# The last pair's steps written out per engine, with SwiGLU in gate and up halves

## The edit

The loops of `last` keep their form for steps 0 to 7. From step 8 on, the order of each of the four engines is written out call by call. The functions of smoothing, quantising, clipping, transposing and of the gate and up products now take one half (gate or up) at a time. The multiplication to probabilities of steps 10 to 15 and the clamp of the inner product move from VectorE to GpSimd, the product of two scales moves to ScalarE. The down products alternate between two banks, and from tile 3 on the up product goes to a bank of its own. The exponentials of a step wait for the probabilities of the step before.

```diff
-        TQ, GU, TI, DN = QB, KV, TB, QB[1]
+        TQ, TI = QB, TB
+        DN = (SB_, PB2[:, 0, :])
+        UP = (KV[:, INNER:2 * INNER], PB2[:, 1, 0:INNER])
+        GATE = KV[:, 0:INNER]
+        JOINT = 3
         LAST = PAIRS - 1
-        STATS, SMOOTH, GATE, INTER, DOWN = range(10, 15)
-        STEPS = DOWN + TILES
-
-        def ffn_tile(n, stage):
-
-            return n - stage if 0 <= n - stage < TILES else None
+        base = SLOTS * LAST
+
+
+        def up_bank(t):
+
+            return UP[t >= JOINT]
...
+            def probabilities(N):
+
+                pool.wait_ge(s_rz, N + 1)
+                pool.wait_ge(s_t, N - 1)
+                nc.gpsimd.tensor_tensor(p_sb[:, N % 2, :, :], e_sb[:, :, :],
+                                        rz[:, :].unsqueeze(2).broadcast_to([P, 4, S]), ALU.mult).then_inc(s_p, 1)
+
+            def smooth(t, h):
                 pool.wait_ge(s_xb, t + 1)
                 if t >= 2:
-                    pool.wait_ge(s_ft, t - 1)
+                    pool.wait_ge(s_ft, 2 * (t - 2) + h + 1)
                 else:
                     pool.wait_ge(s_flo, t + 1)
-                for n in range(2):
-                    nc.gpsimd.tensor_tensor(xs[t % 2][:, n, :], xb[:, :], inv_gu[n], ALU.mult).then_inc(s_xs, 1)
-
-            def clip(t):
-                pool.wait_ge(s_qm, 2 * t + 2)
-                nc.gpsimd.tensor_scalar(xs[t % 2], xs[t % 2], ROUND + QMAX, ROUND - QMAX, ALU.min, ALU.max)\
-                  .then_inc(s_clip, 1)
+                nc.gpsimd.tensor_tensor(xs[t % 2][:, h, :], xb[:, :], inv_gu[h], ALU.mult).then_inc(s_xs, 1)
+
+            def clip(t, h):
+                pool.wait_ge(s_qm, 2 * t + h + 1)
+                nc.gpsimd.tensor_scalar(xs[t % 2][:, h, :], xs[t % 2][:, h, :], ROUND + QMAX, ROUND - QMAX,
+                                        ALU.min, ALU.max).then_inc(s_clip, 1)
+
+            def inner_clamp(t):
+                pool.wait_ge(s_prod, t + 1)
+                nc.gpsimd.tensor_scalar(ib[:, :], prod, SWIGLU_LIMIT, -SWIGLU_LIMIT, ALU.min, ALU.max)\
+                  .then_inc(s_ib, 1)
...
             def last():
-                for n in range(STEPS):
-                    if (t := ffn_tile(n, SMOOTH)) is not None:
-                        smooth(t)
-                    if n < 12:
-                        rotate(q_job(LAST, n), q_dst(n // 4 + 1, n % 4))
-                    if n in K_SLOTS and n < 12:
+                for n in range(8):
+                    rotate(q_job(LAST, n), q_dst(n // 4 + 1, n % 4))
+                    if n in K_SLOTS:
                         rotate(q_job(LAST, n) + 1, k_dst((K_SLOTS.index(n) + 1) % 2))
                     for r, (kind, m, slot) in enumerate(OWN):
                         if slot == n:
                             split(PIECES * LAST, len(NEXT) + r, 1, kind, m)
-                    if n == 7:
-                        fold_rows()
-                    if n in (8, 9):
-                        fold_gate_up(n - 8)
-                    if n == 10:
-                        weight_rest(0, wgu[1][0], wgu_raw[0], wgu[0][0])
-                    if n == 11:
-                        for k in range(IC):
-                            fold_down(k)
-                    if n == 12:
-                        for k in range(IC):
-                            weight_rest(2 + k, wd[1][k], wd_raw[k], wd[0][k])
-                    if (t := ffn_tile(n, INTER)) is not None:
-                        inner_clip(t)
-                    if (t := ffn_tile(n, SMOOTH)) is not None:
-                        clip(t)
-                    if (t := ffn_tile(n, GATE)) is not None:
-                        inner_smooth(t)
-                    if (t := ffn_tile(n, STATS)) is not None:
-                        inverse_deviation(nc, pool, c, s_var, s_rstd, t, t + 1, 3 + t)
-                    if n == 10:
-                        weight_rest(1, wgu[1][1], wgu_raw[1], wgu[0][1])
+                fold_rows()
+                fold_gate_up(0)
+                fold_gate_up(1)
+                rotate(q_job(LAST, 8), q_dst(3, 0))
+                gate_up_rest(0)
+                fold_down(0)
+                rotate(q_job(LAST, 9), q_dst(3, 1))
+                down_rest(0)
+                gate_up_rest(1)
+                probabilities(base + 10)
+                rotate(q_job(LAST, 9) + 1, k_dst(1))
+                fold_down(1)
+                rotate(q_job(LAST, 10), q_dst(3, 2))
+                down_rest(1)
+                probabilities(base + 11)
+                inverse_deviation(nc, pool, c, s_var, s_rstd, 0, 0 + 1, 3 + 0)
+                smooth(0, 0)
+                smooth(0, 1)
+                rotate(q_job(LAST, 11), q_dst(3, 3))
+                inverse_deviation(nc, pool, c, s_var, s_rstd, 1, 1 + 1, 3 + 1)
...
+                inner_clamp(0)
+                inner_smooth(0)
+                clip(2, 0)
+                clip(2, 1)
+                inverse_deviation(nc, pool, c, s_var, s_rstd, 4, 4 + 1, 3 + 4)
+                smooth(4, 0)
+                inner_clip(0)
+                smooth(4, 1)
+                inverse_deviation(nc, pool, c, s_var, s_rstd, 5, 5 + 1, 3 + 5)
+                clip(3, 0)
+                inner_clamp(1)
...
+                inner_clip(5)
+                inner_clamp(6)
+                inner_smooth(6)
+                inner_clip(6)
+                inner_clamp(7)
+                inner_smooth(7)
+                inner_clip(7)
 
...
                 act.wait_ge(s_max, N + 1)
+                if N > base + 10:
+                    act.wait_ge(s_p, N)
...
+            def scale_product(t):
                 p = t % 2
-                for n in range(2):
-                    nc.scalar.activation(xs[p][:, n, :], xs[p][:, n, :], ACT.Identity, bias=magic[:, 0:1],
-                                         scale=rs[:, p, n:n + 1]).then_inc(s_qm, 1)
-
-            def to_stationary(t):
-                act.wait_ge(s_ft, t + 1)
+                act.wait_ge(s_rs, t + 1)
+                if t >= 2:
+                    act.wait_ge(s_prod, t - 1)
+                nc.scalar.activation(sc_gu[:, p:p + 1], sc[:, p, 0:1], ACT.Identity, scale=sc[:, p, 1:2])\
+                  .then_inc(s_scgu, 1)
+
+            def to_stationary(t, h):
+                act.wait_ge(s_ft, 2 * t + h + 1)
                 if t:
-                    act.wait_ge(s_gu, t)
-                for n in range(2):
-                    nc.scalar.activation(q_t[:, n, :, :], TQ[n][:, :].rearrange("p (k t) -> p k t", k=KC),
-                                         ACT.Copy, bias=-ROUND).then_inc(s_qt, 1)
+                    act.wait_ge(s_gu, 2 * t - 1 + h)
+                nc.scalar.activation(q_t[:, h, :, :], TQ[h][:, :].rearrange("p (k t) -> p k t", k=KC),
+                                     ACT.Copy, bias=-ROUND).then_inc(s_qt, 1)
 
             def gate(t):
-                act.wait_ge(s_gu, t + 1)
+
+                act.wait_ge(s_gu, 2 * t + 2 if t < JOINT else 2 * t + 1)
                 if t:
                     act.wait_ge(s_prod, t)
                 else:
                     act.wait_ge(s_rot, q_job(LAST, 11) + 1)
-                nc.scalar.activation(th, GU[:, 0:INNER], ACT.Tanh, scale=sc[:, t % 2, 0:1]).then_inc(s_th, 1)
+                nc.scalar.activation(th, GATE, ACT.Tanh, scale=sc[:, t % 2, 0:1]).then_inc(s_th, 1)
...
+                exps(base + 12)
+                scale_product(0)
+                quantise(0, 0)
+                quantise(0, 1)
+                round_ot(base + 11)
+                round_pt(base + 12)
+                to_stationary(0, 0)
+                exps(base + 13)
+                quantise(1, 0)
+                scale_product(1)
+                round_ot(base + 12)
+                quantise(1, 1)
+                to_stationary(0, 1)
+                exps(base + 14)
+                round_pt(base + 13)
+                round_ot(base + 13)
+                exps(base + 15)
...
-            def inner(t):
+
+            def gate_product(t):
                 dve.wait_ge(s_th, t + 1)
-                nc.vector.scalar_tensor_tensor(out=th, in0=th, scalar=1.0, in1=GU[:, 0:INNER],
+                nc.vector.scalar_tensor_tensor(out=th, in0=th, scalar=1.0, in1=GATE,
                                                op0=ALU.add, op1=ALU.mult).then_inc(s_m, 1)
+
+            def product(t):
                 dve.wait_ge(s_m, t + 1)
                 dve.wait_ge(s_scgu, t + 1)
-                nc.vector.scalar_tensor_tensor(out=prod, in0=GU[:, INNER:2 * INNER], scalar=sc_gu[:, t % 2:t % 2 + 1],
+                dve.wait_ge(s_gu, 2 * t + 2)
+                if t:
+                    dve.wait_ge(s_ib, t)
+                nc.vector.scalar_tensor_tensor(out=prod, in0=up_bank(t), scalar=sc_gu[:, t % 2:t % 2 + 1],
                                                in1=th, op0=ALU.mult, op1=ALU.mult).then_inc(s_prod, 1)
-                dve.wait_ge(s_prod, t + 1)
-                if t:
-                    dve.wait_ge(s_xi, t)
```

(328 more changed lines are left out.)

244 lines of the change are left out of this document (175 added, 69 removed).

## The computation

```python
n = layernorm(x)
q, k = rope(n @ wq), rope(ctx @ wk)            # 32 query heads, 8 key/value heads of 128
v = ctx @ wv
attn = softmax(q @ k.T / sqrt(128) + mask)
x = x + tanh(g_xattn[1]) * ((attn @ v) @ wo)

n = layernorm(x).astype(bfloat16)
def quant(y, inv):                             # per row, 8-bit steps held in float
    y = y * inv
    s = maximum(max(abs(y)) / 127, 1e-8)
    return clip(round(y / s), -127, 127), s
qg, sg = quant(n, inv_gate); qu, su = quant(n, inv_up)
gate = (qg @ w_gate.T) * sg * s_wgate          # 512 -> 256
up   = (qu @ w_up.T) * su * s_wup              # 512 -> 256
inter = clip(silu(gate) * up, -10, 10).astype(bfloat16)
qi, si = quant(inter, inv_inter)
x = x + tanh(g_ffn[1]) * (qi @ w_down.T) * si * s_wdown   # 256 -> 512
```

## Baseline

| what | value |
| --- | --- |
| median of three runs | 840.76 us (840.5 to 844.48) |
| the profiled execution: its own time, its span | 842.73 us, 840.9 us |
| granted TensorE clock, mean of the span | 0.973 |
| TensorE busy (matmul) | 772.4 us, 92% |
| VectorE busy | 658.5 us, 78% |
| ScalarE busy | 352.2 us, 42% |
| GpSimd busy | 381.1 us, 45% |

### One profiled run, no edit

One profiled execution on the slowest core, in us unless ns is written; L12 is line 12 of the kernel. 1 busy time (PEld: TensorE's weight loads), 2 busy tenths in 40 slices (PEclk: granted clock), 3 DMA queues, 4 the chain that ended last, 5 costly groups with the idle time before them and its releaser, 6 DMA issues.

```text
span 840.9 us, 12571 instructions
## 1 busy us (share of the span) xinstructions
PE 772.4 (92%) x4276; PEld 612.2 (73%) x4276; DVE 658.5 (78%) x1230; ACT 352.2 (42%) x1064; POOL 381.1 (45%) x324
## 2 busy tenths in 40 slices
PE   2899998888989999999999999999999999969975
PEld 1566565777767788887878888877888888758754
DVE  5689888887988877768788777787877777798972
ACT  2687776221233333333343333434333243236641
POOL 2778787415363433324253332434423333386541
PEclk9999999997999999999999999999999999988995
DMA  8301140101021111011020100102101020100010
GB/s 248 116 26 50 25 106 1 39 0 51 1 76 51 38 38 51 26 38 39 26 64 26 51 26 26 49 28 64 38 26 38 25 89 16 51 16 1 27 37 37
DMA packets 37460, 37.43 MB, mean 45 GB/s; under 512 B 2912, under 2 KB 27232, under 8 KB 37408
## 3 DMA queue, kind: packets, MB, share of 16 engines
q1 hardware_dynamic: 35184, 32.81, 13.2%
q10 hardware_dynamic: 2224, 3.94, 1.5%
HBM read 34.64 MB, written 2.10 MB: 44 GB/s over the span
## 4 chain that ended last, share of the span: by engine, by line
PE 61%; DVE 7%; POOL 4%; issue 3%; ACT 2%; POOLq 0%; DVEq 0%
PE SB L1596 6%; PE QB L1476 6%; PE QB L1478 6%; PE QB L1477 6%; PE ROW L1477 6%; PE ROW L1476 6%; PE ROW L1478 6%; PE KV L1476 4%; PE PB L1569 3%; PE KV L1478 3%; PE KV L1477 3%; DVE rope_b L1242 2%; PE KV L1660 2%; PE TB L1539 2%; POOL dense L974 1%
## 5 line engine op out<-in xcount | busy, mean ns | idle before, releaser
L974 POOL TENSOR_TENSOR dense<-rope_a,rope_b 128x512 f32<-128x512 f32 x62 | 79.3, 1279 | 167.4 <-DVE rope_b L1242 167.4
L1108 ACT ACTIVATE ot_hi<-PB 128x512 fp32r<-128x512 f32 x64 | 38.3, 598 | 197.1 <-PE PB L1569 197.0
L1099 ACT ACTIVATE e_sb<-masked,nmax 128x64 f32<-128x64 f32 x256 | 86.1, 337 | 59.3 <-DVE nmax L1271 58.9
L1476 PE MATMUL QB<-xT_hi,wq_lo 128*128 128x512 f32 x256 | 106.4, 416 | 0.0
L1477 PE MATMUL ROW<-wo_lo,ot_hi 128*128 128x512 f32 x256 | 101.7, 397 | 0.0
L1476 PE MATMUL ROW<-wo_hi,ot_lo 128*128 128x512 f32 x256 | 101.3, 396 | 0.0
L1478 PE MATMUL ROW<-wo_hi,ot_hi 128*128 128x512 f32 x256 | 101.0, 395 | 0.0
L1478 PE MATMUL QB<-xT_hi,wq_hi 128*128 128x512 f32 x256 | 101.0, 394 | 0.0
L1477 PE MATMUL QB<-xT_lo,wq_hi 128*128 128x512 f32 x256 | 100.9, 394 | 0.0
L1239 DVE TENSOR_TENSOR rope_a<-QB,rope 128x512 f32<-128x512 f32 x62 | 42.8, 691 | 71.8 <-PE QB L1478 71.3
L1280 DVE TENSOR_TENSOR p_sb<-e_sb,rz 128x256 f32<-128x256 f32 x64 | 86.8, 1356 | 2.2
(11 more groups left out here) (200 smaller groups left out, 1902.1 us busy)
## 6 DMA issues: line engine op xcount, KB each, us to landing
raw<-in_wq SPq DMA_DIRECT2D x32, 256.0 KB, 2.8
raw<-in_wo SPq DMA_DIRECT2D x32, 256.0 KB, 2.6
ctx_two<-in_ctx SPq DMA_DIRECT2D x16, 256.0 KB, 3.7
x_sb<-in_x SPq DMA_DIRECT2D x8, 256.0 KB, 7.7
ctx_raw<-in_ctxT ACTq DMA_DIRECT2D x1, 2048.0 KB, 13.1
raw<-in_wv SPq DMA_DIRECT2D x8, 256.0 KB, 2.7
raw<-in_wk SPq DMA_DIRECT2D x8, 256.0 KB, 2.9
out<-x_sb SPq DMA_DIRECT2D x8, 256.0 KB, 2.0
```

The source lines that it names most:

```text
L974: nc.gpsimd.tensor_tensor(dst, a, b, ALU.add).then_inc(s_rot, 1)
L1099: nc.scalar.activation(e_sb[:, r, :], masked[:, r, :], ACT.Exp, bias=nmax[:, r:r + 1], accum_out=zsum[:, r:r + 1]).then_inc(s_exp, 1)
L1476: nc.tensor.matmul(out, lhs[1], rhs[0], start=first, stop=False)
```

## Forecast, written ahead of the run

No engine was taken as full; TensorE's idle time and low clock were to give back 4 and 1 us first, 1 in the middle, 4 and 2 in the last two stretches: 840.8 - 12 = 829 us, range 820 to 838 us.

## On the chip

Change in run time: -2.7%.

| kernel | median | ratio to before, 95% interval |
| --- | --- | --- |
| before | 842.62 us (four runs, those of above among them) | |
| after | 821.25 us (818.99 to 822.79) | 0.9734 [0.9712, 0.9755] |

The kernel is 21.4 us faster. Its profiled execution took 820.62 us and spans 818.8 us. Up to step 8 the two traces keep the same time: its masking on VectorE starts at 717.62 us, against 717.59 us before. All of the 22.1 us between the two spans comes after that.

What follows compares the result with a forecast made beforehand.

Steps and rivals of the forecast that it cites:

- No engine is full after step 8: Last pair from step 8: no engine full all the time; TensorE idle 24.8 us from 740 us, partly at low clock.
- VectorE, 90% busy in the middle, is the second constraint: Middle stretch: VectorE, busy 36.02 of 40 us, gives probabilities (5.8 us in six) and clamp (3.3 us in eight) to GpSimd.
- Halves and a second down bank: Gate's transposes and products begin before up's are ready; the down product's read leaves the path; no size given.
- In the first stretch (740 to 760 us): TensorE no longer waits for the first tile's clipping: 4 of 6.6 us idle come back, with 1 us of clock.
- In the middle (760 to 800 us): Middle stretch: 1 of TensorE's 3.0 us idle was expected back.
- In the last two stretches (800 us to the end): Of 6.0 and 9.2 us idle, 4 come back, and 2 us of clock; the eight tiles' chain through four engines stays.
- The final tile's 11 us: End of the kernel: the final tile's 11 us from its products (829.9) to the end were expected to stay.
- The other way out: Rival: one late operation in fixed queues holds back each of eight tiles by 2.1 us, 846 us; slower by over 0.5%: 0.10.
- the idle time of the tail: Last two stretches: of TensorE's 6.0 and 9.2 us idle, 4 us were expected back.
- the clock: TensorE's granted clock, held by a fuller TensorE: 1 us back in the first stretch, 2 us in the last two.

## Afterwards

### Why the prediction found the direction and half of the gain

The prediction was 829 us, within 820 to 838 us. The measured 821.3 us lies at the lower edge of that range: the gain is 21.4 us where 12 were forecast.

The main cause of the measured outcome, 842.6 to 821.3 us, is the new written order together with the halves, that is, calls for gate and up that wait each for their own input. With these two alone, the probabilities, the clamp and the banks as before, the kernel took 827.5 us (ratio 0.9827 [0.9792, 0.9862]); 14.7 of the 21.4 us, about two thirds, stay. Neither does it alone. The new order with whole tiles took 842.0 us (ratio 0.9987 [0.9969, 1.0005]); halves in the old loops took 838.4 us (0.9944 [0.9921, 0.9968]). The order brings the last attention output forward, from 811.4 to 794.0 us in the traces, by letting the attention run ahead of the SwiGLU; but then more tiles are left, and with whole tiles they take 47.9 us from there to the end, where it was 29.6 us. With halves this remainder is 40.5 us where gate and up stand side by side (832.0 us) and 36.6 us where other work stands between them (827.5 us; the intervals of the two overlap slightly). The last tile's way, from the conversion of its rows to bfloat16 to the addition of its down product, falls with it: 32.8, 25.9 and 21.9 us; so does TensorE's idle time from step 8 of the last pair on: 24.6, 18.4 and 13.7 us. The new banks take the remainder to 33.3 us and the time to 822.9 us.

Point by point:

- *No engine is full after step 8; 24.8 us of TensorE's time are idle and a part runs at a low clock.* Right. From step 8 on its idle time fell from 24.7 to 8.9 us, and its busy time by 6.3 us for the same products, at a mean granted clock of 0.98 in place of 0.89.
- *VectorE, 90% busy in the middle, is the second constraint and is relieved by the move to GpSimd.* Wrong as a source of time. The move of the probabilities and the clamp alone, in the kernel before, cut VectorE's busy time from step 8 on by 9.4 us (91.0 to 81.6) and gave 843.1 against 842.1 us (ratio 1.0002 [0.9981, 1.0023]). In the kernel after, taking it back costs 1.6 us, not clear of noise. The Trainium skill, in "Perfetto Trace Analysis", section "Identifying the Most-Contended Engine", takes occupancy as the measure for VectorE, for TensorE the share of its weight loads (beside its arithmetic rate) in place of its matmul time, and says to optimise the most-contended engine first. From 760 to 800 us VectorE was busy 36.0 of 40 us and TensorE's weight loads 31.3 us, yet relieving VectorE won nothing. The Trainium skill's "Perfetto Trace Analysis", section "Optimization Strategy", says that interleaving regimes with different busiest engines may help. The kernel before interleaves attention and SwiGLU already; of two runs that interleave them in the new order, the one with whole tiles brought nothing (842.0 us) and the one with halves 10 us (832.0 us).
- *Halves and a second down bank let the next product start earlier.* Right, but the sum gave them no term of their own. The up product's own bank and the two down banks are worth 4.6 us with the work on VectorE (827.5 to 822.9 us; the intervals, [0.9792, 0.9862] and [0.9733, 0.9795], just touch) and 6.8 us in the kernel after (828.0 to 821.3 us, clear of noise).
- *In the first stretch (740 to 760 us) 4 of 6.6 us idle come back, and 1 us of clock.* Right in kind: 5.5 us came back, and the granted clock rose from 0.79 to 1.00, so this term was mis-sized by 1.5 us. Before, TensorE stood 6.4 us ahead of the first tile's transposes; after, these start at 756.8 us against 755.2 us, with attention work done in between.
- *In the middle (760 to 800 us) 1 of 3.0 us idle comes back.* 1.5 us did.
- *In the last two stretches (800 us to the end) 4 of 15.2 us idle come back, and in all 3 us of clock, for the eight tiles' chain through four engines stays.* This is the step that failed: 9.0 us of idle time went, and TensorE's busy time, which goes with the clock, fell by 6.3 us in all. One tile's chain did stay as long as it was (29.9 us on average before, 30.2 us after), but the chains overlap more. Before, each tile's stages were tied to a step of the attention: the down products were added 9.3 us apart while it ran and 8.4 us apart over all eight (778.8 to 837.8 us). After, they follow each other every 4.5 us (784.5 to 815.7 us), TensorE is busy 57.5 of the 60 us from 740 to 800 us, and its granted clock is 1.00 there.
- *The final tile's 11 us stay.* Nearly: from the end of its gate and up products to the end of the span it is 9.5 us, and 1.37 us of that the last down product, which took 2.09 us at the low clock before.
- *The other way out: a fixed order in which one late call holds back all behind it, 846 us.* It did not happen in the kernel after, but two other kernels show a late call that holds back what stands behind it. With both halves tied in an order written for free halves ScalarE waits 8.5 us at one such call, and the time is 851.8 us. With the first tile's transposes and products moved on TensorE and ScalarE alone, and not on VectorE, VectorE waits 4.2 us at one, and the time is 849.6 us; most of that loss is TensorE's busy time, which rose by 6.5 us at a lower clock.

So the range held although two terms of the sum, the idle time of the tail and the clock, were taken at less than half of what they became, and the halves and banks had no term. The sum also started from 840.8 us, where the median before is now 842.6 us.

What stays open: how the 14.7 us divide between order and halves has no single answer, since the two depend on each other; the tied and the whole-tile orders were not tried with the new banks; the product of scales on ScalarE and the earlier preparation of the weights on GpSimd, both part of every run with the new order, were never tested by themselves; and the last 1.6 us of the move to GpSimd are not shown.

### What to carry to other kernels

When two pieces of work are interleaved, count both the time at which the first one ends and the time that what is left of the second takes; here an order that brought the first forward by 17 us lengthened the second by 18 us and won nothing (842.0 us), and the gain came once the pieces were halves that wait for their own input. Move a call in the queues of all engines that wait for its result: moved in two queues of four, it made this kernel 0.8% slower. Relief of a 90% busy engine won nothing here; test it by itself before it is given a term.

### What the runs showed of the hardware

VectorE's same operation took very different times before. The multiplication to probabilities took 0.42 us or 1.41 us, the conversion of the normalised rows to bfloat16 0.55 us or 2.61 us. From VectorE's timeline of the kernel before:

```profile
740.19 1.41 DVE L1280 TENSOR_TENSOR p_sb<-e_sb,rz 128x256 f32<-128x256 f32 x1
...
744.43 2.61 DVE L1390 TENSOR_SCALAR xb<-x_sb,mv,rstd 128x512 bf16<-128x512 f32 x1 [0.31 <-POOL rstd L63]
...
772.46 0.42 DVE L1280 TENSOR_TENSOR p_sb<-e_sb,rz 128x256 f32<-128x256 f32 x1
...
776.53 0.55 DVE L1390 TENSOR_SCALAR xb<-x_sb,mv,rstd 128x512 bf16<-128x512 f32 x1
```

And GpSimd's at the same time:

```profile
740.03 1.29 POOL L974 TENSOR_TENSOR dense<-rope_a,rope_b 128x512 f32<-128x512 f32 x1 [0.20 <-DVE rope_b L1242]
...
744.36 2.40 POOL L1027 TENSOR_TENSOR ctx_lo<-wgu_raw,ctx_hi 128x1024 fp32r<-128x1024 f32 x1
```

Both long ones end about 0.3 us after the GpSimd operation that had begun before them (741.32 and 746.76 us; they end at 741.60 and 747.04 us). The Trainium skill, in "SBUF — State Buffer", section "Who interferes with whom", says that the two engines share a port pair under an exclusive lock. An operation of VectorE with two inputs in SBUF, as the multiplication, contends with an operation of GpSimd that reads SBUF; in a mode of VectorE that uses both ports, which conversions can enter, whoever issues first holds the pair for its whole instruction. The trace agrees for these two. So of the 5.8 us that the six multiplications from 740 us on took before, about 3.3 us were waiting for GpSimd, an estimate from six times the undisturbed 0.42 us.

The long conversion stands in the chain of waits that ended in the first tile's transposes at 755.2 us. In the new order GpSimd has done both of its 2.4 us operations on the gate and up weights by 738.4 us, and the same conversion, at 746.60 us, takes 0.55 us. No run shows what that alone is worth.

GpSimd takes 0.61 us for the multiplication that VectorE does in 0.42 us undisturbed, and 0.62 us for the clipping of a half where the whole took 1.05 us: the halves cost 1.6 us more in all on GpSimd (10.0 against 8.4 us) and paid all the same.
